# Adding one residual tile a step earlier, and moving two ScalarE copies out of the same step

### Which function is being tuned?

```python
x = L0_attn_x                                     # 16 sequences x 512 rows x 256
xn = _layernorm(x)
xp = xn @ W_x.T                                   # dt_lowrank 64, B 16, C 16
dt = softplus(dt_lowrank @ W_dt.T + b_dt)
h  = exp(dt * A) * h + dt * B * xn                # scan over the 512 rows, 16 states
x  = x + (sum over states of h * C) + xn * D_param
xh = _layernorm(x)
rw = _gating(xh, sim_matrix, gates)               # weights of 16 experts for each row
q, k, v = einsum('bte,bted->btd', rw, xh @ {q,k,v}_proj[e])
attn  = softmax(causal(q k^T / 8)) @ v
return x + einsum('bted,edc->btc', attn * rw, o_proj)
```

### What does the change do?

VectorE adds the residual of row tile 2 at the end of step 4, after the gating, instead of in step 5 after the two scans. ScalarE's normalization of the next input (`xn`) goes from step 5 to step 4, and the doubling of the values (`vv`) from step 5 to step 9, without the waits that it had.

```diff
-RESIDUAL_AT = {0: [0], 1: [1], 5: [2], 6: [3]}
+RESIDUAL_AT = {0: [0], 1: [1], 4: [2], 6: [3]}
...
                         if n == 5:
-                            for k in range(2):
-                                wait_read(act, i, f"e{NE - 1}.{k}")
-                            a.activation(vv[:], qkv[:, :, 2 * HD:3 * HD].unsqueeze(2).broadcast_to([P, T, 2, HD]),
-                                         ACT.Copy).then_inc(v_twice, 1)
                             wait_filled(act, i, "q")
...
-                    if "prepare" in on and n == 5:
+                    if "prepare" in on and n == 4:
                         b = i + 1
                         wait_read(act, i, "stat")
...
+                    if "attend" in on and n == 9:
+                        a.activation(vv[:], qkv[:, :, 2 * HD:3 * HD].unsqueeze(2).broadcast_to([P, T, 2, HD]),
+                                     ACT.Copy).then_inc(v_twice, 1)
...
+            def residual(i, n):
+
+                for t in RESIDUAL_AT.get(n, []) if "output" in stages_of(i) else []:
+
+                    if t == 0:
+                        wait(dve, out_stored, (i - 3) * 16)
+                        dve.wait_ge(x2c_moved, (i - 2) * 16)
+                    wait_filled(dve, i, f"op{t}")
+                    w.tensor_tensor(outt[:, t, :], shared(f"op{t}")[:, 0:D], x2c[:, t, :],
+                                    ALU.add).then_inc(freed(f"op{t}"), 1)
...
-                    for t in RESIDUAL_AT.get(n, []) if "output" in on else []:
-
-                        if t == 0:
-                            wait(dve, out_stored, (i - 3) * 16)
-                            dve.wait_ge(x2c_moved, (i - 2) * 16)
-                        wait_filled(dve, i, f"op{t}")
-                        w.tensor_tensor(outt[:, t, :], shared(f"op{t}")[:, 0:D], x2c[:, t, :],
-                                        ALU.add).then_inc(freed(f"op{t}"), 1)
+                    if n != 4:
+                        residual(i, n)
...
                     if "project" in on and n == 4:
                         gating(i)
+                    if n == 4:
+                        residual(i, n)
```

More of the change, by code:

```diff
@@ L713, in one @@
                             empty(i, "dtl", dtl[0:LOW, :], shared("dtl")[0:LOW, :])
+                    if "attend" in on and n == 9:
+                        a.activation(vv[:], qkv[:, :, 2 * HD:3 * HD].unsqueeze(2).broadcast_to([P, T, 2, HD]),
+                                     ACT.Copy).then_inc(v_twice, 1)
+                    if "prepare" in on:
+                        b = i + 1
                         if n == 10:
```

### Where does the old version spend its time?

The page is one execution under the profiler, slowest core; times in us unless marked ns, Lnnn a source line. Parts: engine busy times, 40 slices in busy tenths (PEclk is TensorE's granted clock), DMA queues, the critical chain, the costliest instruction groups (busy, mean ns, idle before and its releaser), DMA issues.

```text
span 1518.5 us, 29770 instructions
## 1 busy us (share of the span) xinstructions
PE 1285.2 (85%) x10740; PEld 1111.1 (73%) x10740; DVE 1274.9 (84%) x2807; ACT 894.8 (59%) x1918; POOL 1294.0 (85%) x638
## 2 busy tenths in 40 slices
PE   2455969899897989899898989989798989989996
PEld 1334858878786878878787877878687887878884
DVE  3868998989898998989898998989899898989540
ACT  2666657575756657575765758565675757564201
POOL 2999989989998999989898999989899998987022
PEclk9556979999999999999999999999999999999997
DMA  4231313234160613415160433416051431512132
GB/s 162 98 141 56 144 40 131 81 123 131 44 210 32 178 45 147 108 64 190 43 210 3 164 90 125 129 43 211 29 166 60 152 102 70 171 43 57 44 79 76
DMA packets 75093, 159.03 MB, mean 105 GB/s; under 512 B 7425, under 2 KB 57794, under 8 KB 66498
## 3 DMA queue, kind: packets, MB, share of 16 engines
q1 hardware_dynamic: 74946, 157.12, 32.2%
HBM read 113.58 MB, written 9.44 MB: 81 GB/s over the span
## 4 chain that ended last, share of the span: by engine, by line
PE 33%; DVE 27%; issue 17%; POOL 14%; ACT 5%; DMA 3%; SPq 0%; DVEq 0%; POOLq 0%; ACTq 0%
PE mb L1111 14%; DVE h L864 11%; POOL yside L479 8%; PE mb L1130 6%; PE hT L1098 5%; POOL v L468 5%; DVE acc L908 4%; ACT ytmp L586 2%; PE mb L1120 2%; PE mb L1139 2%; DVE y L888 2%; DMA late<-rw_rows 2%; PE mb L1213 2%; POOL mixT L491 2%; DVE qkv L908 1%
## 5 line engine op out<-in xcount | busy, mean ns | idle before, releaser
L864 DVE TENSOR_TENSOR_SCAN h<-abar,v 128x512 f32<-128x512 f32 x512 | 619.6, 1211 | 10.2 <-POOL v L468 8.6
L572 ACT ACTIVATE abar<-dt,negA 128x512 f32<-128x512 f32 x480 | 333.2, 694 | 361.9 <-DVE h L864 361.7
L468 POOL TENSOR_TENSOR v<-u,bb 128x1024 f32<-128x1024 f32 x224 | 528.1, 2362 | 5.6 <-DMA u<-u_next 5.5
L1111 PE MATMUL mb<-whi,xhi 128*128 128x192 f16 x2048 | 506.9, 248 | 3.0 <-DVE outt L1024 1.4
L1111 PE MATMUL mb<-wlo,xhi 128*128 128x192 f16 x2048 | 506.6, 247 | 0.0
L1111 PE MATMUL mb<-whi,xlo 128*128 128x192 f16 x2048 | 506.5, 247 | 0.0
L479 POOL TENSOR_TENSOR yside<-yside,ytmp 128x768 f32<-128x768 f32 x224 | 413.4, 1845 | 86.3 <-ACT ytmp L586 85.6
L1098 PE MATMUL hT<-ident,h 128*128 128x128 f32 x2048 | 288.1, 287 | 137.2 <-ACT ytmp L586 72.4
L1098 PEld LDWEIGHTS hT<-ident,h 128*128 128x128 f32 x2048 | 240.9, 148 | 172.4 <-DVE h L864 139.0
L908 DVE SCALAR_TENSOR_TENSOR acc<-mb,rws,acc 128x192 f32<-128x192 f32 x896 | 312.5, 406 | 40.4 <-PE mb L1111 38.2
L1130 PE MATMUL mb<-wo,mixT 128*128 128x256 f32 x1024 | 256.7, 411 | 45.4 <-DVE outt L1024 39.7
(11 more groups left out here) (134 smaller groups left out, 1256.8 us busy)
## 6 DMA issues: line engine op xcount, KB each, us to landing
bb<-b_rows SPq DMA_DIRECT2D x64, 1024.0 KB, 8.5
late<-rw_rows SPq DMA_DIRECT2D x64, 512.0 KB, 7.5
xt<-x_dram SPq DMA_DIRECT2D x16, 512.0 KB, 5.8
dt<-dt_next SPq DMA_DIRECT2D x16, 512.0 KB, 6.9
u<-u_next SPq DMA_DIRECT2D x16, 512.0 KB, 7.5
late<-x2a SPq DMA_DIRECT2D x16, 512.0 KB, 2.9
late<-late SPq DMA_DIRECT2D x16, 512.0 KB, 3.8
out_dram<-outt SPq DMA_DIRECT2D x16, 512.0 KB, 3.0
```

The source lines that it names most:

```text
L468: g.tensor_tensor(v[:, n % 4], src[:], bb[:, n, :].unsqueeze(1).broadcast_to([P, CH, L]), ALU.mult).then_inc(v_done, 1)
L572: a.activation(abar[half][:], src[:, half, :], ACT.Exp, scale=negA[:, half, n:n + 1]).then_inc(abar_done, 1)
L864: w.tensor_tensor_scan(h[:, n % 2, half, :], abar[half][:], v[:, n % 4, half, :], 0.0, ALU.mult, ALU.add).then_inc(scan_done, 1)
L1111: ins = m.matmul(dst, s[:, xs, c, t * P:(t + 1) * P], wt[:, c, e * QKV:(e + 1) * QKV], start=j == 0, stop=j == len(parts) - 1)
```

### How fast was the old version?

| | before |
|---|---|
| median time | 1514.48 us |
| profiled execution: time / span | 1520.26 / 1518.5 us |
| mean granted TensorE clock | 0.936 |
| TensorE (PE) busy | 1285.2 us, 85% |
| VectorE (DVE) busy | 1274.9 us, 84% |
| ScalarE (ACT) busy | 894.8 us, 59% |
| GpSimd (POOL) busy | 1294.0 us, 85% |
| chain that ended last | PE 33%, DVE 27%, issue 17%, POOL 14%, ACT 5%, DMA 3% |
| output projection, L1130, matmul | 1024 matmuls, 256.7 us busy, idle before them 45.4 us, of it 39.7 us ended by DVE outt L1024 |
| residual, L1024 | 64 additions of 411 ns, idle before them 47.7 us |
| normalization of the next input, L695 | 64 pieces of about 602 ns, four for each pass |
| doubling of the values, L666, in the pass shown below | 0.63 us |

### What happened to the run time?

The kernel now needs 3.0% less time.

The changed kernel took 1469.24 us (median of 4 runs, 1468.15 to 1470.46), the kernel before 1514.38 us beside it (1509.36 to 1519.71): a ratio of 0.9702, 95% interval 0.9668 to 0.9736, or 45.1 us less. The profiled execution took 1469.05 us with a span of 1467.1 us and a mean granted clock of 0.949; before, the span was 1518.5 us at 0.936. The profiled execution before (1520.26 us) was 5.9 us above its median, so the traces show a larger difference, 51.4 us, than the medians do.

What follows compares the result with a forecast made beforehand. The prediction took a VectorE-TensorE hand-over around step 5 as the bound: a mean gain of 3.9 us a pass, about 3.5 after GpSimd's cap, times 14 passes is 49 us, giving 1465 us, between 1450 and 1485.

Steps and rivals of the forecast that it cites:

- VectorE's late residual holds tile 3: Step 5: VectorE adds tile 2's residual only at 652.35; at 649.8 instead, TensorE's tile 3 starts about 2.6 us earlier.
- The idle time costs clock as well: Step 5: tile 3 takes 6.66 us after the idle time against 3.70 for tile 2; removing the gap restores it.
- Half of the passes have the slow tile, 3.0 us each: About half the passes have a slow tile 3; slow passes gain 5.6 us, fast ones 2.6, mean 3.9.
- ScalarE's moves count for nothing beyond keeping the gain, as left in step 5 they would delay the next decay: ScalarE's pieces of 2.1 and 0.6 us leave step 5 for steps where ScalarE waits for VectorE; no gain counted.
- GpSimd caps the pass: GpSimd, busy 82.19 of 87.50 us, lets no pass shrink much beyond 5 us, leaving about 3.5 us a pass.
- 14 passes times 3.5 us, 49 us: Whole kernel: a gain of about 3.5 us in each of 14 passes, 49 us.
- Slower if the clock falls anyway: Tile 2 takes 6.66 instead of 3.70 us and VectorE waits 1.1 us each pass: 1530 us; slower has chance 0.02.

### Why was the prediction right, and where it was not?

The kernel was forecast at 1465 us, between 1450 and 1485, and took 1469.24 us against 1514.38 before. The cause of the 45 us is a wait of two layers in step 5. VectorE released PSUM bank 0 late, so that TensorE stood still for 3.0 us ahead of output tile 3 and then often did it at a lower clock. Behind that, ScalarE had 2.1 us of normalization to do in step 5 before it could free the same bank again, which showed only once the first wait was gone. With the residual moved alone the kernel took 1500.5 us, with ScalarE's two pieces moved alone 1513.3 us (before: 1514.6), with both 1469.2 us.

- **VectorE's late residual holds tile 3.** Right. The prediction had the residual at 649.8 instead of 652.35 us and tile 3 2.6 us earlier; TensorE's idle time ahead of it went from 3.01 to 0.40 us, and a pass at full clock from 84.82 to 82.37 us, 2.45 us less. A pass with the slow tile fell from 87.77 us by 5.4, where the prediction allowed at most 5.2.
- **The idle time costs clock as well.** Right in kind. In the kernel before, tile 2 took 3.70 us and tile 3, right behind 3.01 us without work, up to 6.78 us. The granted clock of such a pass was 0.96 to 0.98 and of a pass without a slow tile 1.00, a share of it spent at the lower of the two levels, 1.2 instead of 2.4 GHz. In the kernel before with that idle time filled with repeated transposes and nothing else changed, tile 3 took 3.72 us or less in every pass and the kernel 1506.1 us, 8.5 us less, though tile 2 was slow in two passes. The Trainium skill, "TensorE: Matmul & The Clock Gate", section "What's actually happening", says that the low clock is the state at rest and activity lifts it; that run agrees, as tile 3 was slow in none of its 13 passes instead of 10.
- **Half of the passes have the slow tile, 3.0 us each.** Nearly right in sum, for reasons that cancel: 10 of 13 had one, five by 1.6 to 1.7 us and five by 3.0 to 3.1, 23.5 us in all or 1.8 us a pass against the 1.5 us assumed. It does not all come back: in the changed kernel 3 passes have a slow tile 2 instead, 5.0 us in sum, which leaves 1.4 us a pass.
- **ScalarE's moves count for nothing beyond keeping the gain, as left in step 5 they would delay the next decay.** That they are needed to keep the gain was right; the path named was not, and no size was given. With the residual early and both pieces left in step 5, VectorE waited for a decay 1.2 us in the whole run, as in the kernels before and after. What came late was the exponential of the gating, 7.0 us of waiting, and above all bank 0 for TensorE: VectorE's idle time ahead of the expert sums behind it was 64.4 us instead of 39.3. The two moves do nothing alone. With the residual early, moving the normalization is worth 31.0 us (1500.5 against 1469.5 us), for about 2.1 us of ScalarE's time a pass. A pass at full clock with the residual alone took 84.25 us, 1.9 us more than the 82.37 of the changed kernel, about 23 us over the 12 passes that have the wait. The rest goes with the clock, by what the traces show: it was below 1.00 in 8 of these 12 passes against 3, and the transposes behind the wait took up to 1.94 us instead of 1.06. Putting only the small exponential ahead of the normalization gave 1501.0 us, so the place of the exponential does not matter; the work ahead of the bank's release does. The doubling of the values is worth nothing: left in step 5 with the other two parts done, the kernel took 1469.5 us. For the normalization's length the Trainium skill, "ScalarE: Activation LUTs", section "What ACT_TABLE_LOAD costs", gives 186 ns plus 0.833 ns for each element of a row plus 93 ns for each pointer operand, an estimate of 585 ns for 256 elements and two pointers; the trace of the kernel before has 602 ns, which agrees within 3%.
- **GpSimd caps the pass.** This step failed. The prediction took 0.4 us off each pass because GpSimd was busy for 82.19 of 87.50 us. That stretch was longer than a pass, with 41 of GpSimd's instructions instead of 40; in whole passes of the kernel before GpSimd was free for 4.4 us of 84.82 and for 7.4 us of 87.77, more than the 2.45 and 5.4 us that went. With 25.5 us of its work left out the changed kernel took 1467.6 us instead of 1469.2, and a pass 82.37 us as before. GpSimd waited 18.8 us longer for ScalarE's products in exchange, which is what an engine does that follows the others. By the chain of waits, step 5 is now held by VectorE's scans and gating and TensorE's products behind them; what holds the rest of a pass at 82.4 us was not tested.
- **14 passes times 3.5 us, 49 us.** There are 13 passes that had the stall and the scans, and 45.1 / 13 is 3.5 us. The forecast came out 4 us too large by the one pass too many. That 3.5 was right is partly luck. Between the two profiled executions the 13 passes lost 50.5 us or 3.9 us each, which is the prediction's mean without the deduction for GpSimd. The medians differ by less because the profiled execution of the kernel before, from which the slow tiles were read, was 5.9 us above its median; the deduction, which has no cause, happens to be as large.
- **Slower if the clock falls anyway.** It did fall in 3 passes, with tile 2 at 5.34 to 5.38 us. VectorE comes to the residual 5.50 us after tile 2 starts, so these were just in time, and it did not wait for them; the 6.66 us that would have held it did not occur. The passes still took 83.17 to 84.48 us instead of 82.37.

### What carries over to other kernels?

Where TensorE waits for a release, price the wait twice: its length, and the work behind it if the clock falls; whether it does is read from the duration of the same instruction before and behind the gap. Before moving one engine's piece out of such a place, write down what each of the other engines has to do until the next release of the same buffer: here ScalarE's list was hidden under the first wait, and without shortening it two thirds of the gain would have stayed away. A busy share of 97% does not make an engine the limit; GpSimd's was that, and lightening it changed a pass by nothing. Count over whole passes, and note whether the profiled execution is a long or a short one before turning its waits into a forecast of the median.

### What did the runs show of the hardware?

- A stretch without work of 3.0 us inside a pass in which TensorE is busy for 76 of 85 us was followed by slow matmuls in 10 of 13 passes. With the residual early and the normalization left in step 5, a wait of 1.05 us ahead of the transposes of the normalized input was followed by slow transposes in 6 of 12 passes: in 3 of the 7 with another wait of 1.04 us just before it and in 3 of the 5 where that one was 0.30 to 0.43 us. Two waits of 0.87 and 0.79 us ahead of tile 2 were followed by a slow tile 2 in none of 13 passes of the kernel before and in 3 of 13 of the changed kernel; what decides between them was not tested.
- Transposes whose result is thrown away kept the clock up: with 1.27 us of waiting left, tile 3 was never slow, and the runs' spread fell from 11 to 3.1 us. That points to the places where the clock fell as a good part of the scatter of the kernel before.
